# A vision tower with token routing: a buffer of its own for the residual tokens, and the scatter of the rows five ticks later

**Profile.** How to read it: one execution, slowest core, us unless ns; L and a number is a source line. 1 busy time by engine, 2 the same in 40 slices (tenths; PEclk the granted TensorE clock), 3 DMA queues, 4 the chain that set the end, 5 groups by cost and what they waited for, 6 DMA issues and landing times.

```text
span 2932.0 us, 55603 instructions
## 1 busy us (share of the span) xinstructions
PE 2150.3 (73%) x20869; PEld 1417.9 (48%) x20869; DVE 2097.7 (72%) x4261; ACT 1680.4 (57%) x1526; POOL 703.2 (24%) x547
## 2 busy tenths in 40 slices
PE   3577776777777776777677777767777868677678
PEld 2434453545454454545354545444454535256467
DVE  2588878786878687886878787878788686733233
ACT  0275767565747566666656575756566666633233
POOL 1113221222313041313122221313041211113044
PEclk6687879796878788887879787888788785868589
DMA  7613030302122130303030212112030000047455
GB/s 93 71 13 49 7 46 7 49 10 38 21 30 30 13 46 13 46 13 45 3 50 10 38 21 37 22 21 38 13 46 1 9 1 5 6 126 170 112 144 150
DMA packets 166505, 121.86 MB, mean 42 GB/s; under 512 B 40343, under 2 KB 157015, under 8 KB 166224
## 3 DMA queue, kind: packets, MB, share of 16 engines
q1 hardware_dynamic: 127632, 91.57, 20.4%
q0 software_dynamic: 14336, 14.46, 1.9%
q10 hardware_dynamic: 24256, 12.00, 1.6%
HBM read 95.64 MB, written 23.02 MB: 40 GB/s over the span
## 4 chain that ended last, share of the span: by engine, by line
PE 38%; DVE 24%; issue 13%; ACT 12%; POOL 7%; DMA 2%; SPq 1%; ACTq 1%; DVEq 0%; POOLq 0%
DVE kbuf L846 6%; PE psum L1415 6%; ACT trig_buf L1208 6%; PE psum L1480 6%; PE psum L1589 5%; PE psum L1605 4%; POOL rstd L559 3%; DVE m L913 3%; ACT trig_buf L1275 3%; DVE bn L774 2%; DVE kbuf L854 2%; PE psum L1400 2%; DVE x_room L787 2%; PE psum L1435 1%; PE psum L1653 1%
## 5 line engine op out<-in xcount | busy, mean ns | idle before, releaser
L1208 ACT ACTIVATE trig_buf<-kbuf 128x2320 f32<-128x2320 int16 x512 | 1067.7, 2134 | 124.6 <-PE psum L1480 91.9
L1480 PE MATMUL psum<-trig_buf,trig_w 128*32 128x290 f32 x8192 | 693.4, 466 | 133.2 <-ACT trig_buf L1208 127.3
L846 DVE TENSOR_SCALAR kbuf<-x2T,lut_s,lut_b 128x580 int16<-128x580 f32 x1024 | 620.6, 667 | 6.9 <-ACT x2T L1171 6.9
L1480 PEld LDWEIGHTS psum<-trig_buf,trig_w 128*32 128x32 f32 x8192 | 238.2, 120 | 447.0 <-ACT trig_buf L1208 230.7
L856 DVE TENSOR_SCALAR kbuf<-kbuf 128x4640 int16<-128x4640 int16 x256 | 354.5, 1385 | 8.8
L1415 PE MATMUL psum<-packed_room,patch_w_room 96*128 96x143 f32 x1024 | 211.6, 384 | 89.3 <-POOL packed_room L583 81.8
L1415 PEld LDWEIGHTS psum<-packed_room,patch_w_room 96*128 96x128 f32 x1024 | 199.2, 276 | 103.8 <-POOL packed_room L583 83.3
L1275 ACT ACTIVATE trig_buf<-psum 73x1160 f32<-73x1160 f32 (+1 forms) x128 | 145.0, 1133 | 182.0 <-PE psum L1589 181.8
L556 POOL TENSOR_SCALAR ve<-mv 116x5 f32<-116x5 f32 x80 | 29.6, 370 | 857.6 <-DVE mv L779 857.4
L1589 PE MATMUL psum<-qk_room 32*73 32x145 f32 (+1 forms) x2048 | 146.9, 426 | 113.2 <-ACT trig_buf L1275 110.0
L913 DVE TENSOR_REDUCE m<-psum 73x8 f32<-73x1160 f32 (+1 forms) x128 | 173.7, 1357 | 71.1 <-PE psum L1571 71.1
(11 more groups left out here) (337 smaller groups left out, 3464.9 us busy)
## 6 DMA issues: line engine op xcount, KB each, us to landing
patch_room<-in_x_dram SPq DMA_DIRECT2D x192, 143.0 KB, 4.3
patch_room<-in_x_dram SPq DMA_DIRECT2D x192, 142.3 KB, 6.0
expert_rows<-pad_rows SPq DMA_DIRECT2D x58, 129.0 KB, 7.4
patch_room<-in_L_ffn_W_dram SPq DMA_DIRECT2D x14, 256.0 KB, 3.5
trig_w<-in_L_ffn_W_dram SPq DMA_DIRECT2D x13, 256.0 KB, 3.3
patch_room<-expert_rows SPq DMA_DIRECT2D x12, 258.0 KB, 4.6
trig_w<-expert_rows SPq DMA_DIRECT2D x11, 258.0 KB, 4.3
patch_room<-in_L_ffn_W_dram ACTq DMA_DIRECT2D x10, 256.0 KB
```

The source lines that it names most:

```text
L846: i = v.tensor_scalar(kbuf[:, b, 1, j], x2T[:, :], lut_s[:, n:n + 1], lut_b[:, n:n + 1], ALU.mult, ALU.add)
L1208: a.activation(trig_buf[:, g % 2, cs], kbuf[:, g % KB, cs], ACT.Sin, bias=MINUS_PI, scale=FROM_LUT).then_inc(t_act, 1)
L1480: i = mm(acc_ps[32 * j:32 * j + 32, half, 0:HALF], trig_w[:, at:at + 32], trig_buf[:, g % 2, cs, j, HALF * half:HALF * half + HALF], start ...
```

**Starting point.**

- median of three runs: 2935.93 us (2934.34 to 2945.39)
- profiled execution: 2933.7 us, span 2932.0 us
- TensorE, matmul: busy 2150.3 us (73%)
- VectorE: busy 2097.7 us (72%)
- ScalarE: busy 1680.4 us (57%)
- GpSimd: busy 703.2 us (24%)
- mean granted clock of TensorE: 0.807 of full speed
- chain that ended last: PE 38%, DVE 24%, issue 13%, ACT 12%, POOL 7%

**Computes.**

```python
h = h + _L0_attn_ref(_layernorm(h), ...)
h = h + _L0_ffn_ref(_layernorm(h), ...)         # sin/cos sums over 64 units
h = h + _L1_attn_ref(_layernorm(h), ...)        # this h is the "residual token"
h = h + _L1_ffn_ref(_layernorm(h), ...)

# in _L1_ffn_ref, x being _layernorm(h):
h = _layernorm(x + o, ln1_g, ln1_b)             # o: attention with 8 heads
t = h.reshape(b * s, d)
probs = jax.nn.softmax(t @ gate_W + gate_b, axis=-1)
idx = jnp.argmax(probs, axis=-1)
gw = jnp.max(probs, axis=-1)
# expert idx of each token: gelu(t @ W1 + b1) @ W2 + b2, times gw
```

**Patch.** The residual tokens `h3_tok` get a buffer of their own. GpSimd copies them into `rows` in tick 20, once the scatter of the chunk before has landed, and counts that as a new step `h3copy`. VectorE, ahead of writing new residual tokens, waits for that copy of the chunk before and no longer for the scatter. The scatter stands in tick 14 in passes that have a back part, behind the back part's work of that tick and ahead of the front part's; in the last pass, which has none, it stays in tick 9. Two small setup rows share the room of `wnew`.

```diff
+SCATTER_TICK = 14
-BACK_POOL = ("epsy", "rstdy", "eps4", "rstd4", "x4b")
+BACK_POOL = ("epsy", "rstdy", "eps4", "rstd4", "x4b", "h3copy")
...
-        h3_tok = rows[:, :, D:2 * D]
+        h3_tok = sb("h3_tok", [TT, NT, D])
...
+        def need_routed(eng, c):
+
+            if not isinstance(c, int) or c > 0:
+                eng.wait_ge(routed, 80 * c)
...
+                if tick == 20:
+                    need_routed(pool, c)
+                    take_waits(pool, pool_waited)
+                    nc.gpsimd.tensor_copy(rows[:, :, D:2 * D], h3_tok[:, :, :]).then_inc(b_pool, 1)
+
+            def route(tick, c, at):
+                if tick == at:
                     need(pool, r_dve, ROUTE_DVE, "run", c)
+                    take_waits(pool, pool_waited)
+                    need(pool, b_pool, BACK_POOL, "h3copy", c)
                     take_waits(pool, pool_waited)
...
-                    if routes:
-                        route(tick, i - 2)
                     if backs:
                         back(tick, i - 1)
+                    if routes:
+                        route(tick, i - 2, SCATTER_TICK if backs else RUN_TICK)
                     if fronts:
                         front(tick, i + 1)
...
-                    need_routed(dve, c)
+                    need(dve, b_pool, BACK_POOL, "h3copy", c - 1)
```

**Outcome.** Slower: a run takes 1.7% more time than it did.

| | before | after |
|---|---|---|
| median | 2936.64 us (4 runs, 2934.34 to 2945.39) | 2988.27 us (4 runs, 2979.59 to 2991.1) |
| ratio | | 1.0169 (95% interval 1.0147 to 1.0191) |
| span of the profiled execution | 2932.0 us | 2987.3 us |
| TensorE, VectorE, ScalarE, GpSimd busy | 2150.3, 2097.7, 1680.4, 703.2 us | 2173.5, 2104.7, 1681.8, 668.4 us |
| mean granted clock of TensorE | 0.807 | 0.806 |

The kernel is slower by 1.7%, about 52 us, while VectorE and ScalarE are busy for nearly the same time. GpSimd has one copy more in each pass and is still busy for less, since the 80 scatters of token rows take 115.5 us in their new place and took 142.5 before. TensorE has the same number of matmuls and is busy 23 us longer; the rest of the loss is idle time.

The account below looks back on a forecast made before the run. VectorE was taken to set the pace, with its chain of waits passing through GpSimd's 1/sqrt and the angle wrap to ScalarE. 70 + 5 - 15 = 60 us, a tenth absorbed, gave plus 54 us: 2990 us, range 2955 to 3022.

Parts of the forecast that it names:

- The main cause: GpSimd's list, tick 14: five scatters ahead of the second layer norm's 1/sqrt delay VectorE, which has no slack; about 70 us.
- The size of the delay: Second layer norm's 1/sqrt: scatter of 8 to 10.7 us loses 4 to 6.5 us in each of 13 passes, 52 to 85 us.
- the wrapped angles: VectorE to ScalarE: the late 1/sqrt was to reach ScalarE, which waits for VectorE's wrap of the angles in 14 places.
- a tenth of it absorbed: Later in a pass: waits there absorb a tenth of the 60 us sum, leaving plus 54 us.
- The removed wait: VectorE's wait for the landed scatter before writing residual tokens, 14.7 us in four of sixteen passes; gain at most about 15 us.
- The copy: GpSimd, behind the layer norm where it is idle: 2.67 us like the bias addition, slowing VectorE under 1 us a pass.
- 70 + 5 - 15: Sum of the forecast for the kernel: about 70 us of delay, 5 us added, 15 us of wait removed, giving 60 us.
- The side named as the strongest way out: ScalarE's four buffers of angles ahead: queues absorb the late layer norm, only the removed wait is left, about 2921 us.

**Why the prediction was right, and which of its terms were not.**

**The main cause.** The scatter was put ahead of the second layer norm's two small 1/sqrt operations in GpSimd's in-order list. VectorE waits for their result in every pass and has no slack there: its wait for it grew from 28.7 to 71.8 us over the kernel. With nothing changed but the scatter moved behind those two operations, the kernel took 2930.45 us and the wait was 28.7 us again. The prediction named this cause; the time, 2988.27 us, lies 2 us from the predicted 2990.

**The size of the delay was too large.** The prediction took a scatter of 8 to 10.7 us, of which 4 to 6.5 us would stick out in each of 13 passes, about 70 us. (8 to 10.7 less the 4.4 us that GpSimd idled there gives 3.6 to 6.3.) Measured are 43 us of added wait, or 3.70 us a pass between VectorE's addition ahead of the second layer norm and the normalization. The scatters take 8.6 us in their new place, and in the pass looked at the first 1/sqrt operation starts 4.3 us late, inside that range. But the two operations behind the scatters take 1.48 us and not 2.89 us, since VectorE has finished its 16-bit angle operations by then; that gives 1.4 us back, and 2.9 us are left in nine of the twelve passes that were measured one by one. In the other three a hole of 3.9 to 4.0 us between two scatters makes it 5.6 to 6.6 us. The Trainium skill, "SBUF — State Buffer", section "SBUF: two separate sides", says that VectorE in a two-port mode and GpSimd shut each other out of their common port pair. The trace fits: the same 1/sqrt operation took 1.20 us with VectorE idle, and 2.30 us when it started just behind one of VectorE's 16-bit operations, ending 1.04 us after that one.

**A second loss was missed.** The prediction had the delay pass to ScalarE through the wrapped angles, and a tenth of it absorbed. That step failed: ScalarE's wait for the angles stayed at 32 us, and in the twelve passes measured nothing was absorbed. The delay goes through TensorE, whose transposes of the late norm stand ahead of the value matmuls that ScalarE waits for; that wait grew from 11.0 to 78.0 us. And TensorE, idle for 2.59 us in the pass looked at, then runs at 1.2 GHz for part of the next four microseconds, and the stretch behind the norm grows by 1.60 us a pass, 19 us in twelve. A pure delay of 3.41 us in the kernel before, with no scatter or copy near it, added 1.67 us in the same place. With four matmuls of no use in TensorE's wait in the changed kernel, the clock stayed at full behind the norm in seven of the nine passes with a short wait, and in four of them the 1.6 us were gone. With eight of them, which ran 1.0 us past the wait, the clock mostly stayed up as well, but the kernel took 2997.94 us. The one with four took 2961.44 us in the median, but one of its five runs 2985.92, so how much of the 27 us is the filled wait is not shown. The Trainium skill, "TensorE: Matmul & The Clock Gate", section "What's actually happening", describes the lower clock as the default, released by recent activity; here the granted clock falls from 1.00 to 0.50 after the idle stretch and stays at 1.00 in most passes where matmuls fill it, which agrees.

**The removed wait was priced rightly.** At most 15 us were predicted. The stretch in which it lay is shorter by 0.65 us a pass, 8 us in twelve, and another wait of 5.6 us, in a later pass, is gone as well: 13 us. All of it had come from the holes between two scatters: the four waits of the kernel before, 14.7 us, stand in the four passes that have one.

**The copy was priced by the wrong row.** It was taken as 2.67 us, like the bias addition, and to slow VectorE by under 1 us a pass. It takes 0.71 to 1.16 us, in the place where GpSimd is idle. With the copy in place but the scatter in its old tick, the stretch beside it was longer by 0.26 us, about 3 us for the kernel.

**Why the sum came out.** 70 + 5 - 15, less a tenth, gave 54 us. By the twelve passes it is 12 x (3.70 + 1.60 - 0.65), or 56 us, with some 2 us from the other stretches; outside them the profiled run got 3 us shorter, which leaves 55 us, and by the medians it is 52. The delay was set too high and the clock's share was left out, and that the two nearly cancel is luck. The side named as the strongest way out, four buffers of angles that absorb the delay, did not happen: the delay does not pass through them.

**What stays open.** The end of a pass, where TensorE's clock is at either level, takes 60.7 to 62.6 us depending on the variant. With buffer and copy and the scatter in its old tick the kernel took 2955.17 us, 20 us above the one before, nearly all of it in that part. That the clock is the cause there was not tested. So differences of up to 20 us between variants of this kernel say little about the change itself; the 52 us here are more, and the stretches show where they lie. What makes the holes of 4 us between two scatters is not known. They stand ahead of the 18th, 35th, 52nd and 69th scatter in all seven profiles, wherever the scatters are placed.

**What to carry to other kernels.**

Before work is moved in the list of an idle engine, look at what stands right behind the new place, and at whether another engine waits for that with no slack. Here the engine was busy 24% of the time, and the place alone decided over 50 us. Put long, patient work such as a scatter behind the short operations that others wait for. When a stall reaches TensorE, look at the granted clock of the matmuls behind it and at whether another engine waits for them: only then does a lower clock add to the stall.

**What the runs showed of the hardware.**

- A stall of TensorE of 2.6 us cost 1.6 us more behind it: the matmul groups of 1.19 and 1.97 us took 1.82 and 2.96 us, at a granted clock of 0.50 to 0.88. With four matmuls of no use in the stall they took 1.19 and 1.97 us again in seven passes of nine.
- A fall of the clock cost little where nobody waited for the matmuls: at 0.57 to 0.58 for some four microseconds with ScalarE busy all the while, the stretch took 16.45 us and not 16.34.
- A float32 matmul of 128x290 with a 128-row, 128-column weight takes 0.51 us at 2.4 GHz and leaves two records in the profile (eight of them: 16 records, 4.07 us). Pricing it by one record is off by a factor of two.
- GpSimd's 1/sqrt of 116x5 elements takes 1.2 us alone and 2.3 us beside VectorE's 16-bit operations; one indirect scatter of 116 rows takes 1.26 to 2.07 us in the new place and up to 3.4 us in the old one.
- Of the 80 scatters, the 18th, 35th, 52nd and 69th, 17 apart, are each preceded by 3.8 to 4.1 us in which GpSimd is idle, in every profile.
